# Self-attention scores from keys and queries stacked as high and low parts, with queries projected two batches ahead

## The chip, the cores and the metric

The kernel runs on one core of one Trainium2 chip. The metric is the device time of one execution in microseconds, as the median of several runs. One profiled execution gives the trace from which all rows below are read.

## What is computed

One decoder layer in float32 over 8 batches of 128 tokens with 512 channels, with a layer norm behind each of three parts: self-attention, cross-attention on a context, and a feed-forward block with rebuilt weights. The change touches the first part alone:

```
qkv = x @ w_qkv                      # 32 query heads, 8 key heads, 8 value heads of 16 channels
xq, xk = rope(xq), rope(xk)          # each key head serves 4 query heads
scores = (xq . xk) / 4, causal
out = softmax(scores) @ xv ; x = layernorm(x + out @ w_o)
```

Float32 products that must be exact enough are built from a high part, which TensorE takes in its one-pass format (`F32R`), and a low part, the rest of the subtraction: `split_product` adds high*high, high*low and low*high, three one-pass matmuls. The self-attention scores were the exception: they were plain float32 matmuls.

## The kernel before

The program is written by hand for five engines, each with its own list of instructions that it works off strictly in order; semaphores tie the lists together. There is no scheduler: the order is the order of the code.

A prologue computes the values of the cross-attention (16 `value_tile`s on TensorE, each copied out by VectorE and spilled to a DRAM scratch), rounds the weights into high and low parts, and projects batch 0. Then `self_iteration(b)` runs for b = 0 to 7 on each engine. An iteration has eight groups g = 0 to 7, one for each key head with its 4 query heads; a slot s = 8b + g is one group of one batch. For a slot:

- TensorE: `self_scores` (into bank 2 or 3), issued two groups ahead of its use
- VectorE: `mask_and_max` (four 128x128 pieces), later `inverse_sums` (a reciprocal)
- ScalarE: `exps` (four exponentials with sums), later `self_turned` (copies the turned probabilities to `pT`)
- GpSimd: `normalise` (128x512, probabilities times reciprocal)
- TensorE: `turn_probs` (four transposes), and every fourth group `self_values`

In group g TensorE issues the scores of slot s + 2, then `turn_probs` of slot s, and then work that fills the group: `self_values`, the output product of the batch before (`self_out`), the projections of the next batch (`project_q`, `project_kv`), and a share of the cross-attention keys (`key_part`, each three 512-column matmuls). VectorE's list in a group is `mask_and_max(s+2)`, `inverse_sums(s+1)`, then extras; ScalarE's is `exps(s+1)`, extras, `self_turned(s)`; GpSimd's is `normalise(s+1)`, then extras.

The scores of a batch before: the roped queries and the roped keys (repeated four times, `k_rep`) were turned by eight transposes (`turn_block`, in groups 4 to 7 of the iteration before); ScalarE copied the queries to `qT`, VectorE spread the keys into a block-diagonal tile `bd` of 128x1024 per pair of groups (`block_diagonal`, a product with a 0/1 mask). One score step is one float32 matmul of 128x512, which TensorE runs as two passes of the whole width:

```
pe.matmul(bank[2 + g % 2][:, :], qT[:, j, :],
          bd[:, j, bass.ts(g % 2, NE), :], start=True, stop=True).then_inc(scores_ready, 1)
```

DMAs are all issued by SyncE (SP), in order; in the self-attention it loads only a slice of the input (`xT_r`) and one of the key weights (`wk_r`) per batch.

Of the kernel before, what the change touches and what calls it, by code (L numbers as in the profile page):

```python
# [29 lines left out]
P = 128  # L30
NB = 8
# [17 lines left out]
C_ID, C_MASK, C_BM, C_COS, C_SIN, C_EPS, C_POW, C_ONE = 0, 128, 256, 264, 280, 296, 297, 298  # L49
C_ALL = 426  # L50
# [16 lines left out]
def decoder_layer(nc, consts_d, x_d, xT_d, ctxT_d, wk_d, wv_d, wqkv_d, wo_d, wq_d, wd_d, fw_d, fm_d, out_d, v_d):  # L67
    with ExitStack() as ctx:
# [7 lines left out]
        bmask = consts[:, C_BM:C_BM + 8]  # L76
# [26 lines left out]
        with ExitStack() as r_kv:  # L103
# [5 lines left out]
            with ExitStack() as r1:  # L109
                wqkv_h = sb("wqkv_h", [P, KT, QKV], F32R, r1)  # L110
                wqkv_l = sb("wqkv_l", [P, KT, QKV], F32R, r1)
                wqkv_r = sb("wqkv_r", [P, 2, QKV], F32, r1)
                qT = sb("qT", [P, NE, P], F32, r1)
                v_tok = sb("v_tok", [P, 2, P], F32, r1)
                v_two = sb("v_two", [P, NG, 2, HD], F32, r1)
# [40 lines left out]
            with ExitStack() as r3:  # L156
# [8 lines left out]
                bd = sb("bd", [P, NE, 8, P], F32, r3)  # L165
# [6 lines left out]
                k_rep = sb("k_rep", [P, DM], F32, r3)  # L172
                wk_r = sb("wk_r", [P, KT, P], F32, r3)
                wk_h = sb("wk_h", [P, KT, P], F32R, r3)
                wk_l = sb("wk_l", [P, KT, P], F32R, r3)
            with ExitStack() as r3:
# [40 lines left out]
        def sem(name):  # L217
# [22 lines left out]
        kv_roped, q_roped, k_rep_ready, q_tok_ready = (sem("kv_roped"), sem("q_roped"), sem("k_rep_ready"),  # L240
                                                       sem("q_tok_ready"))
        blkT_ready, qT_ready, bd_ready, v_two_ready = (sem("blkT_ready"), sem("qT_ready"), sem("bd_ready"),
                                                       sem("v_two_ready"))
# [57 lines left out]
        BLOCK_BANK = (0, 1, 0, 1)  # L301
# [102 lines left out]

        block = ctx.enter_context(nc.Block())
# [3 lines left out]
        def _(sp):  # L409
# [30 lines left out]

            x_load(0)
# [8 lines left out]
            for t in range(2 * NB):  # L450
                spill(t)
                if t % 2 == 1 and t // 2 + 2 < NE:
                    wo_load(t // 2 + 2)
# [4 lines left out]
            wk_load(1)  # L458
            for b in range(2, NB):
                x_load(b)  # L460
                wk_load(b)
# [100 lines left out]
        def _(pe):  # L562
# [7 lines left out]
            def value_part(t, k):  # L570
                h, tok, cols = t // 8, bass.ts(t // 2 % 4, P), bass.ts(t % 2, DM)
                return split_product(bank[t % 8][:, :], cT_h[h][:, k, tok], cT_l[h][:, k, tok],
                                     wv_h[:, k, cols], wv_l[:, k, cols], k == 0, k == KT - 1)

            def value_tile(t):

                pe.wait_ge(v_copied, t - 7)
# [15 lines left out]
            for t in range(8, 13):  # L593
                value_tile(t)

            def key_part(g, h, k):

                if k == 0:
# [4 lines left out]
                    elif g == 0:  # L603
                        pe.wait_ge(v_copied, 16)
# [25 lines left out]
            def early_rows(b):  # L630

                if b == 0:
                    pe.wait_ge(k_copied, 2 * NG)
                    pe.wait_ge(qT_ready, 4 * NB)
                    pe.wait_ge(bd_ready, 4 * NB)
# [18 lines left out]
            def project_kv(b):  # L654
# [3 lines left out]
                if b > 0:  # L658
                    pe.wait_ge(qT_ready, 4 * b)
                    pe.wait_ge(bd_ready, 4 * b)  # L660
# [6 lines left out]
            def project_q(b, lo, hi):  # L667
# [3 lines left out]
                if lo == 0 and b > 0:  # L671
                    pe.wait_ge(qT_ready, 4 * b - 1)
                    pe.wait_ge(bd_ready, 4 * b - 1)
# [7 lines left out]
            def turn_block(b, j):  # L681

                if j == 0:
                    pe.wait_ge(k_rep_ready, b + 1)
                    pe.wait_ge(q_tok_ready, b + 1)
                if j >= 2:
                    pe.wait_ge(qT_ready, 4 * b + j - 1)
                    pe.wait_ge(bd_ready, 4 * b + j - 1)
                to = bank[BLOCK_BANK[j]]
                pe.transpose(to[:, 0:P], q_tok[:, bass.ts(j, P)], ident)  # L690
                pe.transpose(to[:, P:2 * P], k_rep[:, bass.ts(j, P)], ident).then_inc(blkT_ready, 1)

            def self_scores(b, g):
                s, j = slot_of(b, g), g // 2
                pe.wait_ge(qT_ready, 4 * b + j + 1)
                pe.wait_ge(bd_ready, 4 * b + j + 1)
                if counted(s - 1):
                    pe.wait_ge(masked, s - 1)
                pe.matmul(bank[2 + g % 2][:, :], qT[:, j, :],  # L699
                          bd[:, j, bass.ts(g % 2, NE), :], start=True, stop=True).then_inc(scores_ready, 1)  # L700

            def turn_probs(s, g):
                pe.wait_ge(norm_done, s + 1)
                if counted(s - 1):
# [5 lines left out]
            def self_values(b, q):  # L710
# [3 lines left out]
                if q == 0:  # L714
                    if b == 0:
                        pe.wait_ge(v_copied, 15)
# [18 lines left out]
            def self_iteration(b):  # L735
                first, last = b == 0, b == NB - 1
                for g in range(8):
# [6 lines left out]
                    if g == 0 and not first:  # L744
                        self_values(b - 1, 1)
                    if g == 4:
                        self_values(b, 0)
                    if g >= 4 and not last:
                        turn_block(b + 1, g - 4)
                    if first and g < 2:  # L750
                        key_part(0, 1, 2 * g)
                        key_part(0, 1, 2 * g + 1)
                    if not last:
                        if g == 0:
                            project_q(b + 1, 0 if first else 2, KT)
                        if g == 1:
                            project_kv(b + 1)
                        for h, k in {3: ((0, 0), (0, 1), (0, 2)), 4: ((0, 3),), 5: ((1, 0), (1, 1)),
                                     6: ((1, 2), (1, 3))}.get(g, ()):
                            key_part(b + 1, h, k)  # L760
                    if g == 7 and b + 2 < NB:
                        project_q(b + 2, 0, 2)
                    if g == 1 and not first:
                        self_out(b - 1, 0, 1)
                    if g == 2 and not first:
                        self_out(b - 1, 1, NE)
# [9 lines left out]
            pe.wait_ge(v_copied, 8 + 2)  # L776
            project_kv(0)
            project_q(0, 0, KT)
            value_tile(13)
            value_tile(14)  # L780
            pe.wait_ge(consts_in, 16)
            turn_block(0, 0)
            turn_block(0, 1)
            value_tile(15)
            turn_block(0, 2)
            self_scores(0, 0)
            self_scores(0, 1)
            key_part(0, 0, 0)
            key_part(0, 0, 1)
            turn_block(0, 3)  # L790
            key_part(0, 0, 2)
            key_part(0, 0, 3)
# [280 lines left out]
        def _(act):  # L1073
# [41 lines left out]
            def q_out(g, r, first, i=0):  # L1115
                n, h, e = 8 * g + r, r // 4, r % 4
                act.wait_ge(q_ready, n + 1)
                if first:
                    act.wait_ge(blkT_ready, 4 * NB)
# [9 lines left out]
            def block_out(b, j):  # L1129
                act.wait_ge(blkT_ready, 4 * b + j + 1)  # L1130
                if counted(8 * (b - 1) + 2 * j + 2):
                    act.wait_ge(scores_ready, 8 * (b - 1) + 2 * j + 2)
                act.activation(qT[:, j, :], bank[BLOCK_BANK[j]][:, 0:P], ACT.Copy).then_inc(qT_ready, 1)  # L1133

# [21 lines left out]
            def self_iteration(b):  # L1156
                first, last = b == 0, b == NB - 1
                for g in range(8):
                    s = slot_of(b, g)
                    if not (last and g == 7):  # L1160
                        exps(s + 1, (g + 1) % 4)
                    if g == 0 and not first:
# [4 lines left out]
                    if g == 2 and first:  # L1167
                        key_out(0, 1)
                    if not last:
                        if g >= 4:  # L1170
                            block_out(b + 1, g - 4)
                        if g == 4:
                            key_out(b + 1, 0)
                        if g == 6:
                            key_out(b + 1, 1)
# [1301 lines left out]
```

## Time and profile before

| what | value |
|---|---|
| median of 3 runs | 979.21 us (978.74 to 979.47) |
| the profiled execution | 978.48 us, of which the span of the trace is 976.7 us |
| granted TensorE clock over the span | 0.998 of full speed |
| TensorE busy over the span | 948.3 us |
| first score step of batch 0 to the end of batch 7 | 58.7 to 275 us, of 976.7 |

The span is what the trace covers from its first to its last instruction; the 1.8 us beside it lie outside. Start times below are us from the span's start. PE is TensorE's matmul side and PEld its weight loads, DVE is VectorE, ACT ScalarE, POOL GpSimd, SP SyncE.

### The profile page before, as it was taken

To read this page: it belongs to the slowest core of one execution; us is meant where nothing else is said; L and a number is where in the kernel's file an instruction comes from. 1 tells how busy PE (TensorE), PEld (TensorE's weight loads), DVE (VectorE), ACT (ScalarE), POOL (GpSimd) and SP (SyncE) were. 2 spreads that over 40 slices of the span, in tenths; PEclk is the share of its full clock that TensorE was granted. 3 is DMA by queue.
4 is the path that set the end of the run, shared out by engine and by line. 5 is a ranking of instruction groups with operands and counts; after the bars stand their busy time and mean duration, and the time that the engine had idled before them with its cause. 6 is when DMAs were issued, how large, how long until landed. Compare 5 with 4: busy or idle time off the path is not lost.

```text
span 976.7 us, 15915 instructions
## 1 busy us (share of the span) xinstructions
PE 948.3 (97%) x4686; PEld 756.7 (77%) x4686; DVE 654.1 (67%) x2147; ACT 557.8 (57%) x1693; POOL 519.8 (53%) x501
## 2 busy tenths in 40 slices
PE   7999999999999999999999999999999999999996
PEld 5876666666568887888888888888877888888885
DVE  5656777667745756565756666575689798766657
ACT  4137676776854465565565556556565555555535
POOL 1025555555516746565555656555345768878423
PEclk9999999999999999999999999999999999999999
DMA  6740000000213224242332324233132333222102
GB/s 236 224 141 22 23 23 22 12 22 23 87 38 98 60 83 129 75 136 88 108 120 61 120 87 129 84 105 101 53 131 87 129 130 116 100 83 91 44 0 87
DMA packets 78259, 85.65 MB, mean 88 GB/s; under 512 B 4576, under 2 KB 55904, under 8 KB 78176
## 3 DMA queue, kind: packets, MB, share of 16 engines
q1 hardware_dynamic: 78016, 84.38, 26.8%
q8 instruction: 39, 0.64, 0.3%
q14 instruction: 44, 0.36, 0.1%
q10 hardware_dynamic: 160, 0.26, 0.1%
HBM read 78.34 MB, written 6.29 MB: 87 GB/s over the span
## 4 chain that ended last, share of the span: by engine, by line
PE 85%; DVE 4%; issue 4%; ACT 3%; POOL 3%; DMA 0%; POOLq 0%; DVEq 0%; ACTq 0%
PE bank L564 17%; PE bank L566 16%; PE bank L565 16%; PE bank L813 5%; PE bank L872 4%; PE bank L875 4%; PE bank L874 4%; PE bank L699 3%; PE bank L1031 3%; PE bank L1033 3%; PE bank L1032 3%; PE bank L823 2%; PE bank L707 2%; PE bank L722 2%; POOL prob L1544 1%
## 5 line engine op out<-in xcount | busy, mean ns | idle before, releaser
L1544 POOL TENSOR_TENSOR prob<-prob,rinv 128x512 f32<-128x512 f32 x128 | 138.5, 1082 | 294.0 <-DVE rinv L1908 294.0
L1138 ACT ACTIVATE prob<-prob,nmax 128x128 f32<-128x128 f32 x512 | 198.6, 395 | 5.7 <-DVE nmax L1900 5.6
L1900 DVE CUSTOM_DVE_ANT_0 prob<-bank,consts 128x128 f32<-128x128 f32 x512 | 117.5, 285 | 36.9 <-issue 36.7
L564 PE MATMUL bank<-wd_h,aT_h 128*128 128x512 f32 x256 | 101.1, 395 | 3.4 <-DVE aT_l L2041 2.8
L2048 DVE TENSOR_TENSOR xs<-bank,xs 128x512 f32<-128x512 f32 x64 | 44.0, 688 | 87.9 <-PE bank L566 87.9
L566 PE MATMUL bank<-wd_h,aT_l 128*128 128x512 f32 x256 | 99.8, 390 | 0.0
L565 PE MATMUL bank<-wd_l,aT_h 128*128 128x512 f32 x256 | 99.7, 389 | 0.0
L1138 ACT ACTIVATION_READ_ACCUMULATOR prob<-prob,nmax 128x1 f32 x512 | 99.2, 194 | 0.0
L1221 ACT ACTIVATE aT_h<-bank 128x512 fp32r<-128x512 f32 x64 | 38.1, 596 | 85.5 <-PE bank L566 83.6
L2041 DVE TENSOR_TENSOR aT_l<-bank,aT_h 128x512 fp32r<-128x512 f32 x64 | 44.0, 688 | 38.0 <-ACT aT_h L1221 35.8
L813 PE MATMUL bank<-kT,qc 128*128 128x128 f32 x512 | 67.4, 275 | 0.0
L699 PE MATMUL bank<-bd,qT 128*128 128x512 f32 x128 | 65.1, 591 | 0.0
L707 PEld LDWEIGHTS bank<-consts,prob 128*128 128x128 f32 x256 | 30.3, 140 | 43.5 <-issue 22.1
L813 PEld LDWEIGHTS bank<-kT,qc 128*128 128x128 f32 x512 | 63.1, 192 | 1.0
L1592 POOL TENSOR_TENSOR cw<-cw,cm 128x384 f32<-128x384 f32 x56 | 61.2, 1092 | 4.1 <-DMA cm<-fm_dram 3.5
L1147 ACT ACTIVATE pT<-bank 128x512 f32<-128x512 f32 x64 | 37.9, 592 | 39.0 <-PE bank L707 21.8
L564 PEld LDWEIGHTS bank<-wd_h,aT_h 128*128 128x128 f32 x256 | 48.0, 188 | 15.5 <-DVE aT_l L2041 5.6
L1644 POOL TENSOR_TENSOR fw<-fw,fm 128x1024 f32<-128x1024 f32 x21 | 55.2, 2631 | 8.4 <-DMA fm<-fm_dram 6.5
L2272 DVE TENSOR_TENSOR xs<-bank,xs 128x512 f32<-128x512 f32 x56 | 37.7, 687 | 30.8 <-PE bank L566 30.8
L566 PEld LDWEIGHTS bank<-wd_h,aT_l 128*128 128x128 f32 x256 | 48.0, 188 | 10.5
L565 PEld LDWEIGHTS bank<-wd_l,aT_h 128*128 128x128 f32 x256 | 48.1, 188 | 10.0
L1890 DVE TENSOR_TENSOR bd<-bank,consts 128x1024 f32<-128x1024 f32 x32 | 38.8, 1216 | 15.6 <-ACT qT L1133 15.5
(213 smaller groups left out, 2714.3 us busy)
## 6 DMA issues: line engine op xcount, KB each, us to landing
cw<-fw_dram SPq DMA_DIRECT2D x56, 192.0 KB, 2.8
cm<-fm_dram SPq DMA_DIRECT2D x56, 192.0 KB, 2.9
fw<-fw_dram SPq DMA_DIRECT2D x21, 512.0 KB, 3.9
fm<-fm_dram SPq DMA_DIRECT2D x21, 512.0 KB, 4.8
wd_r<-wd_dram SPq DMA_DIRECT2D x32, 256.0 KB, 4.7
wraw<-wq_dram SPq DMA_DIRECT2D x12, 512.0 KB, 4.4
v_scratch<-v_st SPq DMA_DIRECT2D x16, 256.0 KB, 2.9
v_r<-v_scratch SPq DMA_DIRECT2D x16, 256.0 KB, 3.5
```

Of the source, the lines that this page charges most:

```text
L564: pe.matmul(out, lh, rh, start=first, stop=False)
L565: pe.matmul(out, lh, rl, start=False, stop=False)
L566: return pe.matmul(out, ll, rh, start=False, stop=last)
L699: pe.matmul(bank[2 + g % 2][:, :], qT[:, j, :], bd[:, j, bass.ts(g % 2, NE), :], start=True, stop=True).then_inc(scores_ready, 1)
L707: mm = pe.transpose(bank[4 + g % 2][:, bass.ts(e, P)], prob[:, g % 4, e, :], ident)
L813: mm = pe.matmul(bank[1 + b % 2][:, bass.ts(e, P)], qc[:, e, bass.ts(b, P)], kT[:, g, bass.ts(b, P)], start=(e == 0), stop=(e == NE - 1), ...
L1138: a = act.activation(prob[:, i, e, :], prob[:, i, e, :], ACT.Exp, bias=nmax[:, i, e:e + 1], scale=-1.0, accum_out=rsum[:, i, e:e + 1])
L1544: pool.tensor_tensor(prob[:, i], prob[:, i], bcast(rinv[:, i, :], P, True), ALU.mult)\
L1592: pool.tensor_tensor(cw[:, :, :], cw[:, :, :], cm[:, :, :], ALU.subtract).then_inc(co_sub, 1)
L1644: pool.tensor_tensor(fw[:, m, :], fw[:, m, :], fm[:, m, :], ALU.subtract).then_inc(fd_ready[m], 1)
L1900: m = dve.tensor_tensor_reduce(prob[:, i, e, :], score_bank[:, bass.ts(e, P)], cmask, -scale, 3.4e38, ALU.add, ALU.min, nmax[:, i, e:e + 1])
L2041: dve.tensor_tensor(aT_l[:, :], bank[5][:, :], aT_h[:, :].bitcast(F32), ALU.subtract)\
```

## The change

The queries and the single copy of the keys (`k_tok`, no repetition) are turned by four transposes and one (`turn_queries`, `turn_keys`). ScalarE rounds the turned rows to high parts `qk_h`, VectorE subtracts to low parts `qk_l`. SP writes both to a DRAM scratch (`q_spill`, `k_spill`: four DMAs of 64 partitions and 128 KB, four of 128 partitions and 64 KB) and reads them back in a stacked form (`q_stack`: four DMAs of 32 partitions and 256 KB into `qS`; `k_stack`: two DMAs of 64 partitions and 256 KB into `bd`). In `qS` and `bd` the 128 partitions hold, for two heads, high and low queries against high and low keys, so that a single one-pass matmul of 256 columns adds all parts for two heads. A score step is now two such matmuls, each with its own stationary block. `qS` and `bd` exist twice, and the empty blocks of `bd` are cleared once in the prologue (`clear`, on GpSimd).

To give this way through DRAM time, queries, keys and values of batch b + 2 are projected in iteration b (before: b + 1), and the filling work is dealt out anew over the groups. The prologue projects batches 0 and 1, between value tiles whose banks are dealt out anew (`value_bank`).

```
-                pe.matmul(bank[2 + g % 2][:, :], qT[:, j, :],
-                          bd[:, j, bass.ts(g % 2, NE), :], start=True, stop=True).then_inc(scores_ready, 1)
+                pe.wait_ge(q_stacked, 64 * (b + 1))
+                pe.wait_ge(k_stacked, 32 * (b + 1))
...
+                for i in range(2):
+                    a = 2 * (g % 2) + i
+                    mm = pe.matmul(bank[2 + g % 2][:, bass.ts(i, 2 * P)], qS[b % 2][:, 4 * a + j, :],
+                                   bd[b % 2][:, g, :, :].rearrange("p h t -> p (h t)"), start=True, stop=True,
+                                   skip_group_check=True)
+                mm.then_inc(scores_ready, 1)
...
+            def q_stack(n):
+                sp.wait_ge(q_spilled, 64 * (n + 1))
+                if n >= 2:
+                    sp.wait_ge(scores_ready, 8 * (n - 1))
+                for hp in range(2):
+                    for r in range(2):
+                        at = 64 * hp + 32 * r
+                        sp.dma_start(qS[n % 2][at:at + 32, :, :].rearrange("p s t -> p (s t)").bitcast(F32),
+                                     q_d[hp].rearrange("l (d a) x -> (l d) (a x)", a=4)).then_inc(q_stacked, 16)
+            def k_stack(n):
+                sp.wait_ge(k_spilled, 64 * (n + 1))
...
+                for hp in range(2):
+                    sp.dma_start(bd[n % 2][64 * hp:64 * hp + 64, :, hp, :].bitcast(F32),
+                                 k_d.rearrange("l r (d g) t -> (l r d) g t", g=NG)).then_inc(k_stacked, 16)
... SP's list, once per batch
+            for b in range(NB - 1):
+                for l in range(2):
+                    q_spill(b + 1, l)
...
+                q_stack(b + 1)
+                for l in range(2):
+                    k_spill(b + 1, l)
+                if b + 3 < NB:
+                    x_load(b + 3)
+                k_stack(b + 1)
+                if b + 2 < NB:
+                    wk_load(b + 2)
... TensorE's self_iteration
+                    if g < 2:
+                        key_part(b, 1, 2 + g)
+                    if b + 2 < NB:
+                        if g == 2:
+                            project_q(b + 2, 0, 1)
+                        if g == 3:
+                            project_q(b + 2, 1, KT)
+                        if g == 6:
+                            project_kv(b + 2)
+                            turn_queries(b + 2)
... ScalarE's and VectorE's
+                    if g == 0 and not last:
+                        qk_round(b + 1, 1)
+                    if g == 7 and b + 2 < NB:
+                        qk_round(b + 2, 0)
-                        if g >= 4:
-                            block_diagonal(b + 1, g - 4)
+                        if g == 0:
+                            qk_rest(b + 1, 1)
+                    if b + 2 < NB:
+                        if g == 4:
+                            rope_q(b + 2)
+                        if g == 7:
+                            rope_kv(b + 2)
+                            qk_rest(b + 2, 0)
```

TensorE, group 0 of an iteration in the middle of the loop, before: scores (`bd,qT`), `turn_probs`, `self_values`, then the second half of the next batch's query projection.

```order
L699 MATMUL bank<-bd,qT 128x512
L707 MATMUL bank<-consts,prob 128x128 x4
L722 MATMUL bank<-pT,v_two 32x512 x4
L564 MATMUL bank<-wqkv_h,xT_h 128x512
L565 MATMUL bank<-wqkv_l,xT_h 128x512
L566 MATMUL bank<-wqkv_h,xT_l 128x512
...
L699 MATMUL bank<-bd,qT 128x512
```

The same place now, up to the next group's scores.

```order
L774 MATMUL bank<-bd,qS 128x256 x2
L786 MATMUL bank<-consts,prob 128x128 x4
L761 MATMUL bank<-consts,k_tok 128x128
L801 MATMUL bank<-pT,v_two 32x512 x4
L641 MATMUL bank<-cT_h,wk_h 128x512
L642 MATMUL bank<-cT_l,wk_h 128x512
L643 MATMUL bank<-cT_h,wk_l 128x512
L774 MATMUL bank<-bd,qS 128x256 x2
```

The scores are two matmuls of half the width, the keys' transpose stands ahead of `self_values`, and one key part of the cross-attention has taken the place of six projection matmuls.

SP's list for one batch in the middle of the loop, before, with the semaphores that each waits for.

```order
L423 DMA xT_r<-xT_dram 128x512 [waits x_l_ready]
L428 DMA wk_r<-wk_dram 128x512 [waits wk_l_ready]
```

SP's list for one batch now; rows left out repeat the row above them.

```order
L463 DMA q_scratch<-qk_h 64x512 [waits q_stacked,qk_h_ready]
...
L463 DMA q_scratch<-qk_l 64x512 [waits qk_l_ready]
...
L484 DMA qS<-q_scratch 32x2048 [waits scores_ready,q_spilled]
L484 DMA qS<-q_scratch 32x2048 x3
L474 DMA k_scratch<-qk_h 128x128 [waits k_stacked,qk_h_ready]
...
L474 DMA k_scratch<-qk_l 128x128 [waits qk_l_ready]
...
L436 DMA xT_r<-xT_dram 128x512 [waits x_l_ready]
L495 DMA bd<-k_scratch 64x8x128 [waits scores_ready,k_spilled]
L495 DMA bd<-k_scratch 64x8x128
L441 DMA wk_r<-wk_dram 128x512 [waits wk_l_ready]
```

Fourteen DMAs were added to the two, and three waits of the new ones are for other DMAs (`q_spilled`, `k_spilled`, and the order behind them).

VectorE, the last group of an iteration, before: the reciprocal is followed by the block-diagonal spread.

```order
L1908 RECIPROCAL rinv<-rsum 128x4 [waits norm_done,exp_done]
L1890 TENSOR_TENSOR bd<-bank,consts 128x1024 [waits scores_ready,qT_ready]
L1898 MEMSET gate_mark 128x1 [waits pT_ready,scores_ready]
```

The same place now: the rotation of the keys two batches ahead, and the low part of the queries.

```order
L2019 RECIPROCAL rinv<-rsum 128x4 [waits norm_done,exp_done]
L1966 TENSOR_TENSOR rope<-bank,consts 128x128 [waits v_two_ready,k_tok_ready,kv_ready]
L1967 TENSOR_TENSOR rope<-bank,consts 128x64
L1968 TENSOR_TENSOR rope<-bank,consts 128x64
L1979 COPY v_tok<-bank 128x128
L1983 TENSOR_TENSOR k_tok<-rope 128x128 [waits qk_turned,kv_roped]
L2002 TENSOR_TENSOR qk_l<-bank,qk_h 128x512 [waits q_spilled,qk_h_ready]
L2009 MEMSET gate_mark 128x1 [waits pT_ready,scores_ready]
```

The four spreads per batch (groups 4 to 7) have gone; in their place the last group has six smaller instructions ahead of the next `mask_and_max`.

## Rows read from the trace of the kernel before

**Rows 1.** The page: shares of the chain that ended last, by engine.
```profile
PE 85%; DVE 4%; issue 4%; ACT 3%; POOL 3%; DMA 0%; POOLq 0%; DVEq 0%; ACTq 0%
```

**Rows 2.** Timeline of TensorE, batch 2: start, duration, instruction, [idle before it].
```profile
118.83 1.02 PE L699 MATMUL bank<-bd,qT 128*128 128x512 f32 x2
...
122.02 0.40 PE L564 MATMUL bank<-wqkv_h,xT_h 128*128 128x512 f32 x1
...
122.71 1.02 PE L699 MATMUL bank<-bd,qT 128*128 128x512 f32 x2
...
124.24 0.28 PE L566 MATMUL bank<-wqkv_h,xT_l 128*128 128x256 f32 x1
124.36 0.28 PE L564 MATMUL bank<-wqkv_h,xT_h 128*128 128x256 f32 x1
...
143.53 0.66 PE L707 MATMUL bank<-consts,prob 128*128 128x128 f32 x4 [0.47 <-POOL prob L1544]
...
145.62 1.02 PE L699 MATMUL bank<-bd,qT 128*128 128x512 f32 x2
```

**Rows 3.** The chain that ended last, batch 2: start, us, what.
```profile
119.00 0.86 PE bank L699 x2
119.85 0.44 PE bank L707 x4
```

**Rows 4.** Timeline of VectorE, ScalarE and GpSimd in the same batch.
```profile
123.77 0.29 DVE L1900 CUSTOM_DVE_ANT_0 prob<-bank,consts 128x128 f32<-128x128 f32 x1 [1.10 <-issue]
...
124.62 0.17 DVE L1908 RECIPROCAL rinv<-rsum 128x4 f32<-128x4 f32 x1
...
124.87 1.04 POOL L1544 TENSOR_TENSOR prob<-prob,rinv 128x512 f32<-128x512 f32 x1 [2.83 <-DVE rinv L1908]
...
142.44 1.04 POOL L1544 TENSOR_TENSOR prob<-prob,rinv 128x512 f32<-128x512 f32 x1 [1.30 <-DVE rinv L1908]
142.73 0.39 ACT L1138 ACTIVATE prob<-prob,nmax 128x128 f32<-128x128 f32 x1
...
144.27 0.58 ACT L1147 ACTIVATE pT<-bank 128x512 f32<-128x512 f32 x1
144.40 0.18 DVE L1908 RECIPROCAL rinv<-rsum 128x4 f32<-128x4 f32 x1
```

**Rows 5.** The page: the block-diagonal spread (count, busy, mean ns, idle before).
```profile
L1890 DVE TENSOR_TENSOR bd<-bank,consts 128x1024 f32<-128x1024 f32 x32 | 38.8, 1216 | 15.6 <-ACT qT L1133 15.5
```

**Rows 6.** DMA issues: size of each and median us from issue to landing.
```profile
wd_r<-wd_dram SPq DMA_DIRECT2D x32, 256.0 KB, 4.7
v_scratch<-v_st SPq DMA_DIRECT2D x16, 256.0 KB, 2.9
v_r<-v_scratch SPq DMA_DIRECT2D x16, 256.0 KB, 3.5
...
xs<-x_dram SPq DMA_DIRECT2D x1, 2048.0 KB, 8.9
...
out<-xs SPq DMA_DIRECT2D x6, 256.0 KB, 2.0
...
out<-xs SPq DMA_DIRECT2D x2, 128.0 KB, 2.5
```

**Rows 7.** Timeline of SP: one issue.
```profile
127.85 0.33 SPq L428 DMA_DIRECT2D wk_r<-wk_dram  x1
```

**Rows 8.** Timeline of TensorE: first scores in batches 1, 6, 7, and what follows batch 7.
```profile
92.00 1.02 PE L699 MATMUL bank<-bd,qT 128*128 128x512 f32 x2
...
226.03 1.02 PE L699 MATMUL bank<-bd,qT 128*128 128x512 f32 x2
...
250.95 1.02 PE L699 MATMUL bank<-bd,qT 128*128 128x512 f32 x2
...
275.11 0.48 PE L564 MATMUL bank<-xnT_h,wq_h 128*128 128x512 f32 x1
```

**Rows 9.** The page: a group of weight loads (count, busy, mean ns, idle before).
```profile
L565 PEld LDWEIGHTS bank<-wd_l,aT_h 128*128 128x128 f32 x256 | 48.1, 188 | 10.0
```

More of the change, by code:

```diff
@@ L743, in self_iteration @@
                     turn_probs(s, g)
-                    if g == 0 and not first:
-                        self_values(b - 1, 1)
+                    if g == 0:
+                        if not last:
+                            turn_keys(b + 1)
+                        if not first:
+                            self_values(b - 1, 1)
+                    if g == 1 and not first:
+                        self_out(b - 1, 0, 2)
+                    if g == 2 and not first:
+                        self_out(b - 1, 2, NE)
                     if g == 4:
                         self_values(b, 0)
[L748 to L752, printed above, removed]
-                    if not last:
[L754 to L759, printed above, removed]
-                            key_part(b + 1, h, k)
[L761 to L766, printed above, removed]
+                    if g < 2:
[8 more added lines that the diff above has]
+                            turn_queries(b + 2)
+                    if not last:
+                        for h, k in {4: ((0, 0),), 5: ((0, 1), (0, 2), (0, 3)), 7: ((1, 0), (1, 1))}.get(g, ()):
+                            key_part(b + 1, h, k)
                     if last:
@@ L1166, in self_iteration @@
                     self_turned(b, g)
-                    if g == 2 and first:
-                        key_out(0, 1)
-                    if not last:
-                        if g >= 4:
[L1171 to L1175, printed above, removed]
+                    if g == 2:
+                        key_out(b, 1)
+                    if g == 6 and not last:
+                        key_out(b + 1, 0)
                     if last:
@@ L1603, in self_iteration @@
                         normalise(slot_of(b, g) + 1, (g + 1) % 4)
-                    if g == 1 and not last:
-                        wk_round(b + 1)
-                        wk_rest(b + 1)
-                    if g == 2 and not first:
+                    if g == 1 and not first:
                         values_twice(b)
+                    if not last:
+                        if g == 2:
+                            wk_round(b + 1)
+                        if g == 3:
+                            wk_rest(b + 1)
                     if g == 4 and not first:
```

306 lines of the change are left out of this document (188 added, 118 removed).

## Prediction

> **What bounds the kernel now.** I read the profile's page first: TensorE is busy for 948.3 of 976.7 us and holds 85% of the chain that ended last [rows 1]. Busy time alone would not decide it, so I went on to the timeline of one batch in the middle of the self-attention, the only part that the change touches. From the first scores of batch 2 to those of batch 3 it is 145.62 - 118.83 = 26.8 us, and in it TensorE idles for 0.47 us, once, for a normalised probability tile [rows 2]. So here the bound is TensorE's list of work, and what is taken off it is gained until something else ends last.
>
> The work of one batch can be added up from row spacings (a matmul's duration overlaps the next one's). Scores take 0.86 each and the four transposes of `turn_probs` 0.44 [rows 3]. A one-pass 512-column matmul takes (122.71 - 122.02)/3 = 0.23, a 256-column one 0.12 [rows 2]. The first group, 118.83 to 122.71, is 3.88 = 0.86 + 0.44 + six 512-column matmuls (1.38) + `self_values`, which leaves 1.2 for the last. A batch is then 8 x 0.86 + 8 x 0.44 + 2 x 1.2 + 48 x 0.23 (12 for queries, 24 for keys of the cross-attention, 12 for the output) + 12 x 0.12 + eight transposes at 0.11 (a quarter of 0.44) = 26.1. With the stall that is 26.6 of 26.8: the list explains the period.
>
> **TensorE's part of the change.** A score step is no longer two passes over 512 columns, but two one-pass matmuls of 256, the second against another stationary block. The nearest rows are the key-value projection's 256-column matmuls, each with a weight load of its own: 0.12 apart [rows 2], so 0.24 for a step. Nothing in that row is cheaper for lack of a load, so I take it; the upper bound is 0.86, no gain. Per batch that is 8 x 0.62 = 5.0 off. Five transposes stand for eight: 0.3 off, of which I count 0.1, since each break between transposes and one-pass matmuls costs some. New list: 26.1 - 5.1 = 21.0 per batch.
>
> **What ends next.** Now the chain of the softmax has to keep up, group by group. From rows: scores end 0.40 after their start (0.12 + the 0.28 of the second), VectorE starts its mask 0.04 after a matmul's end (122.71 + 1.02 against 123.77), needs 0.85 until its reciprocal, GpSimd starts 0.25 after that and takes 1.04, and TensorE starts 0.05 later (142.44 + 1.04 against 143.53) [rows 2, 4]. As VectorE's list puts the mask of slot s + 1 ahead of the reciprocal of slot s, scores in one group release `turn_probs` in the next, which stands 0.24 behind that group's scores. So two groups cannot stand closer than 0.44 + 0.85 + 0.25 + 1.09 - 0.24 = 2.39 us. By the same prices the new groups hold 2.77, 2.75, 2.75, 2.75, 2.57, 2.75, 2.65 and 2.06 us of TensorE work: only the last is too short, and costs 0.33.
>
> A second stall comes in group 0. There ScalarE's copy of the last batch's heads waits for `self_values`, and the exponentials of group 2 stand behind it: `self_values` ends 0.24 + 0.33 + 0.44 + 0.2 (key transpose) + 1.2 = 2.4 after the group's start, two copies of 0.49 follow, then exponentials until the reciprocal (144.40 - 142.73 = 1.67), 0.25 and 1.09: 6.4 [rows 4]. `turn_probs` of group 2 would be ready at 2.77 + 0.33 + 2.75 + 0.24 = 6.1. Stall 0.3. The period becomes 21.0 + 0.33 + 0.3 = 21.7, 5.1 less than 26.8.
>
> Costed at nothing, with their cover: VectorE loses four spreads of 1.2 per batch [rows 5] and gets low parts of about 0.9; its extra work in the last group (some 1.6) lies between a reciprocal and a mask that wait for ScalarE and TensorE, and would cost up to its length without that. ScalarE changes four small copies for one of 0.5 and one of 0.25, behind exponentials that take 1.54 per group (142.73 to 144.27) [rows 4]; with the 0.49 copy its list fills 2.0 of a group. GpSimd's list is as long as before; two clears stand in the prologue, while TensorE works on value tiles.
>
> **The way through DRAM.** None of the rows shows a write followed by a read in this place, so I bound it by landings [rows 6]. Take 0 as the first scores of an iteration; the scores of the next batch are due in group 6, at 17.0 with the two stalls. The low queries are ready at about 1.0 (last group's VectorE list). Issues cost 0.33 each [rows 7]. Spill: 1.4 for two issues, 2.5 for a landing of 64 partitions: 3.9. Stack, four issues and 4.7 (the `wd_r` loads, also four of 256 KB in a row): 9.6. The key spills are issued behind the stack, at 5.3 to 6.3, and land at 9.2 by the 2.9 row, at 10 to 11 behind the stack's bytes. The key stack: 11.5 + 3.5 = 15. Two us of room, so nothing is paid in the likeliest case. Bounds: with 2.0 per landing it ends at 12, with 4.7 throughout at 19, two past due. What waits behind it on SP are the next loads of `xT_r` and `wk_r`, which TensorE needs most of an iteration later.
>
> A rule of the Trainium skill speaks against this part. The Trainium skill, "SBUF — State Buffer", section on the DMA port swizzle, says that partitions 0 to 63 or 64 to 127 reach no more ports than 32 of them, half of what 128 reach, with half the bandwidth. The trace has one row that agrees in kind: 128 KB from 64 partitions land in 2.5, twice as much from 128 in 2.0 [rows 6]. By that rule both stacks move at half rate. My sum goes by the rows above; what the rule makes of the time is the first rival.
>
> **The sum.** Span by stretch [rows 8]. Batches 1 to 5 (92.00 to 226.03, 134.0): 5 x 5.1 = 25.5 off. Batch 6 (24.9 now) has no projections left, several of its groups fall to the 2.39 limit, about 21.0: 3.9 off. Batch 7 (250.95 to 275.11, 24.2) is held up by layer-norm and cross-attention work on all engines; six score steps at 0.62 are 3.7, two key parts come in (1.4), and I take 2 off. Ahead of 92.00: batch 0 saves about 6 on scores, but the projections of two batches stand there, batch 0's first three groups hold only some 1.5 of TensorE work against the 2.39 limit (2.7 lost), `key_part` waits once for its only bank (0.8), and the spills of batch 1 queue behind the 2 MB load of `xs`, which takes 8.9 to land (2 lost). I count 1 off. Together 32.4: the profiled execution's 978.5 gives 946.1. It ran 0.7 below the median of the runs, so **947**.
>
> **Rivals.**
> - *The stacked rows come late* (what the port rule above would do, or any slower hop). TensorE then waits in group 6 of every batch for `qS` or `bd`. With half rate on the stacks, 1 MB at half of the 2048 KB in 8.9 us is about 9 in place of 4.7 for the first hop; partly covered, the end moves to 17 to 19.5. Each us past 17 costs one per batch, for six batches: up to 15, **950 to 962**. For it: SP works its list in order, so the hops add up. Against it: 2 us of room by rows.
> - *Weight loads limit the scores.* A load of 128x128 has a duration of 0.19 [rows 9]; if two loads in a row could not overlap, a step is 0.38: 64 x 0.14 = 9 more, **956**. Against it: the 0.12 spacing, loads included [rows 2].
> - *The softmax lists hold tighter than added up*, through waits between four engines that I have not seen: half a us more in each batch's group chain twice over, 6 to 7 us, **953**.
> - *No change.* If scores kept the two-pass price, or the 3.35 us of a group were the softmax chain's and not TensorE's, **975 to 979**. Against it: VectorE idles 1.10 before the mask, GpSimd 2.83 before a tile, both for TensorE in the end [rows 4].
> - *Slower.* Three hops in series stand before each batch's scores, with 4.7 us until and between their issues, and a lead of 17; every us past it is paid in six batches. The 32 us are used up when the last row lands at 17 + 5.4 = 22.4, that is at 5.9 us per hop. Such landings are seen only behind 2 MB (8.9); at 8.9 a hop the end is at 31.4, 14 past due, and the time about **1030**. Against it: the queue is nearly empty in this stretch, and rows of such sizes say 2.0 to 4.7.
>
> **How the numbers follow.** Likeliest, 0.55: hidden round trip, 947, by itself 938 to 952 (no stall at all, and a prologue without its losses, gives 938). Late rows 0.25, weight loads 0.07, tighter lists 0.08, no change 0.02, slower 0.03. The range takes in the first four and leaves out the ends of late rows with loads together: 936 to 962. A measurement of this kernel tells 0.2% from no change; faster by more than that 0.95, within it 0.02, slower 0.03.
>
> **What would show it.** `bd,qS` matmuls 0.12 apart, and turns of probabilities 0.24 to 0.3 behind them; a period near 21.7 between the first scores of batches 1 to 5; idle of 0.3 on TensorE before `turn_probs` in groups 0 and 2, released by GpSimd, and none before scores; the last `bd` landing some 15 us behind an iteration's start. A wait of TensorE for a DMA in group 6 would show the first rival, spacings of 0.19 the second, GpSimd-released idle in most groups the third. I am wrong if the period stays over 24.

## The result

The changed kernel takes 956.66 us (median of 4 runs, 955.93 to 957.25) where the kernel before took 978.98 in the same session (978.28 to 979.47): a ratio of 0.977, with a 95% interval of 0.9755 to 0.9789. It is faster, inside the range, but 22.3 us were gained where 32.4 were forecast. The likeliest case was not what happened; the first rival was.

The profiled execution took 957.03 us with a span of 955.2, against 976.7 before. Of the chain that ended last TensorE's share fell from 85% [rows 1]:

```profile
PE 75%; DVE 7%; issue 7%; POOL 4%; ACT 4%; DMA 3%; SPq 1%; POOLq 0%; DVEq 0%; ACTq 0%
```

"issue", DMA and SP's queue now hold 11% together. That is no measure of what was lost: the kernel with both edits (below), in which TensorE waits for no stacked row, has nearly the same shares.

```profile
PE 74%; DVE 7%; issue 6%; POOL 4%; ACT 4%; DMA 3%; SPq 1%; POOLq 0%; DVEq 0%; ACTq 0%
```

What was lost shows in TensorE's timeline. First the start of iteration 0, the first scores of batch 1 (issued in group 6 of iteration 0), and the starts of iterations 1, 6 and 7, to be held against [rows 8]:

```profile
70.62 0.40 PE L774 MATMUL bank<-bd,qS 128*128 128x256 f32 x2
...
90.98 0.77 PE L774 MATMUL bank<-bd,qS 128*128 128x256 f32 x2 [5.41 <-issue]
...
97.21 0.40 PE L774 MATMUL bank<-bd,qS 128*128 128x256 f32 x2
...
210.14 0.40 PE L774 MATMUL bank<-bd,qS 128*128 128x256 f32 x2
...
232.05 0.39 PE L774 MATMUL bank<-bd,qS 128*128 128x256 f32 x2
```

TensorE stood 5.41 us before the first scores of batch 1, and the profile names nothing that it waited for ("issue"). In the code a wait for the stacked rows stands there (`q_stacked`, `k_stacked`); that it is this wait is shown by the first experiment, in which it goes. So iteration 1 starts 5.2 us later than before, at 97.21 in place of 92.00. From there to batch 6 it is 112.9 us where it was 134.0 [rows 8]. Next, one batch in the middle. The row at 115.49 holds the first scores of batch 2, the one at 137.36 those of batch 3; iteration 2 runs from 120.16 to 142.05:

```profile
115.49 0.47 PE L774 MATMUL bank<-bd,qS 128*128 128x256 f32 x2 [1.07 <-issue]
...
120.16 0.40 PE L774 MATMUL bank<-bd,qS 128*128 128x256 f32 x2
120.74 0.66 PE L786 MATMUL bank<-consts,prob 128*128 128x128 f32 x4 [0.18 <-POOL prob L1636]
...
126.12 0.40 PE L774 MATMUL bank<-bd,qS 128*128 128x256 f32 x2
126.57 0.65 PE L786 MATMUL bank<-consts,prob 128*128 128x128 f32 x4
...
129.13 0.40 PE L774 MATMUL bank<-bd,qS 128*128 128x256 f32 x2
129.36 0.60 PE L786 MATMUL bank<-consts,prob 128*128 128x128 f32 x4
...
137.36 0.48 PE L774 MATMUL bank<-bd,qS 128*128 128x256 f32 x2
...
142.05 0.40 PE L774 MATMUL bank<-bd,qS 128*128 128x256 f32 x2
```

Two things are to be seen. A score step is as short as forecast: from 129.13 to the transposes at 129.36 it is 0.23. And the period is 142.05 - 120.16 = 21.9 in a batch that hardly waits for its rows, while the one ahead of it, with a wait of 1.07, took 120.16 - 97.21 = 22.95. Such waits stand in other batches too: 0.53 at 159.78, 1.97 at 183.60, 0.74 at 227.46. SP's timeline of the same batch shows what stands ahead of the rows:

```profile
119.56 1.11 SPq L463 DMA_DIRECT2D q_scratch<-qk_h  x2
121.47 1.08 SPq L463 DMA_DIRECT2D q_scratch<-qk_l  x2
124.35 1.72 SPq L484 DMA_DIRECT2D qS<-q_scratch  x4
126.17 0.84 SPq L474 DMA_DIRECT2D k_scratch<-qk_h  x2
127.05 1.01 SPq L474 DMA_DIRECT2D k_scratch<-qk_l  x2
...
132.37 1.23 SPq L495 DMA_DIRECT2D bd<-k_scratch  x2
```

The key stack is issued 132.37 - 120.16 = 12.2 us behind the iteration's start, when the key spills have landed, and the scores that need it start 5.0 later, at 17.2. By the forecast they were due at 17.0. The landings of the whole run, in the view of DMA issues (size of each, median us to landing):

```profile
qS<-q_scratch SPq DMA_DIRECT2D x32, 256.0 KB, 4.4
wd_r<-wd_dram SPq DMA_DIRECT2D x32, 256.0 KB, 4.9
...
bd<-k_scratch SPq DMA_DIRECT2D x16, 256.0 KB, 4.1
...
k_scratch<-qk_h SPq DMA_DIRECT2D x16, 64.0 KB, 4.8
k_scratch<-qk_l SPq DMA_DIRECT2D x16, 64.0 KB, 4.4
```

The smallest transfers here, 64 KB of keys, land as late as the stacks of 256 KB, or later. They stand behind 1 MB of query stack.

One more cost came with the long wait. The view by stretches of time around it (busy time and count of each engine, then the granted clock, DMA share and GB/s):

```profile
85.00:91.00 6.00, 0.59 (x4) 0.19 (x2) 0.00 (x0) 1.21 (x7) 0.52 (x1) 0.72 0.56 152
91.00:92.50 1.50, 1.50 (x7) 1.50 (x8) 0.71 (x8) 0.00 (x0) 0.00 (x0) 0.50 0.00 0
92.50:94.00 1.50, 1.50 (x9) 1.50 (x9) 0.31 (x5) 1.36 (x5) 1.04 (x1) 0.50 0.00 0
```

Behind 5.4 us in which TensorE did nothing, its granted clock was 0.50 (1.2 of 2.4 GHz) for over 3 us. Groups 6 and 7 of batch 0 took 97.21 - 90.98 = 6.2, against 142.05 - 137.36 = 4.7 for the same work in batch 2.

### The profile page after: what moved, and what is told of

The parts are those of the page before. It is cut to its first block, busy times and chain, and to the rows that moved or that the text cites. A ratio compares the mean times of both kernels' runs of the same rounds, so it can differ in the third digit from the quotient of the medians.

```text
span 955.2 us, 15914 instructions
## 1 busy us (share of the span) xinstructions
PE 912.7 (96%) x4662; PEld 751.0 (79%) x4662; DVE 621.3 (65%) x2131; ACT 555.4 (58%) x1677; POOL 525.3 (55%) x503
## 4 chain that ended last, share of the span: by engine, by line
PE 75%; DVE 7%; issue 7%; POOL 4%; ACT 4%; DMA 3%; SPq 1%; POOLq 0%; DVEq 0%; ACTq 0%
PE bank L641 14%; PE bank L643 14%; PE bank L642 14%; PE bank L898 5%; PE bank L960 4%; PE bank L959 4%; PE bank L957 4%; PE bank L1116 3%; PE bank L1118 3%; PE bank L1117 3%; PE bank L908 2%; POOL prob L1636 2%; PE bank L786 2%; ACT prob L1228 2%; DVE prob L2011 1%
## 5 line engine op out<-in xcount | busy, mean ns | idle before, releaser
L786 PE MATMUL bank<-consts,prob 128*128 128x128 f32 x256 | 40.6, 282 | 8.2 <-POOL prob L1636 7.9
L2158 DVE TENSOR_TENSOR pT_l<-bank,pT_h 128x512 fp32r<-128x512 f32 x64 | 43.5, 680 | 2.7 <-ACT pT_h L1307 2.7
L642 PE MATMUL bank<-w_l,hT_h 128*128 128x512 f32 x112 | 43.6, 389 | 0.0
```

The costliest lines, as they stand in the source:

```text
L642: pe.matmul(out, lh, rl, start=False, stop=False)
L786: mm = pe.transpose(bank[4 + g % 2][:, bass.ts(e, P)], prob[:, g % 4, e, :], ident)
```

## The experiments

Three theories about the missing 10 us were to be told apart: the stacked rows come late because of what stands ahead of them on SP's queue (theory A), stacks that write half of the partitions are slow in themselves, or the softmax's lists are tighter than added up. Nine kernels were run. Times are medians, and ratios go by the kernel before on the same chip (979.5 to 979.7 there).

### The load of xs behind batch 1's stacks

```diff
-            sp.wait_ge(wv_l_ready, KT)
-            sp.wait_ge(ctx_l_ready, 2 * KT)
-            sp.dma_start(xs[:, :, :], x_d.rearrange("b p m -> p b m")).then_inc(res_in, 16)
             for b in range(NB - 1):
...
                 if b + 2 < NB:
                     wk_load(b + 2)
+                if b == 0:
+                    sp.wait_ge(wv_l_ready, KT)
+                    sp.wait_ge(ctx_l_ready, 2 * KT)
+                    sp.dma_start(xs[:, :, :], x_d.rearrange("b p m -> p b m")).then_inc(res_in, 16)
```

> Only the 2 MB load of xs moves, from ahead of batch 1's query spills to behind its key stack. Theory A (the gain that is missing is TensorE's wait for stacked rows, and in batch 0 it is the load of xs that makes them late): the wait of 5.4 us before the first scores of batch 1 shrinks to under 1, the slower clock behind it goes too (groups 6 and 7 took 6.2 there against 4.7 in batch 2), so 5.5 to 7 us off the changed kernel: about 950. Rival B (four hops in series are too long for batch 0's groups, whatever is ahead of them): the wait stays over 3, 2 us off at most: 955. Rival C (something else than DMA holds the first scores): nothing moves, 957. The waits in the later batches stay in all three.

Measured: 947.89 us, ratio 0.968 (0.966 to 0.969), some 9 us off the changed kernel. The start of iteration 0, the first scores of batch 1 and the start of iteration 1:

```profile
72.16 0.40 PE L775 MATMUL bank<-bd,qS 128*128 128x256 f32 x2
...
86.89 0.40 PE L775 MATMUL bank<-bd,qS 128*128 128x256 f32 x2
...
91.49 0.40 PE L775 MATMUL bank<-bd,qS 128*128 128x256 f32 x2
```

The wait before batch 1's scores is gone altogether, and iteration 0 takes 19.33 in place of 26.59. The 7.3 are the wait of 5.4 and 1.9 more; 1.6 of these lie in groups 6 and 7, which take 4.6 at a granted clock of 1.00 here and took 6.2 behind the wait. Elsewhere this profile, of the slowest of the four runs (949.95), gains nothing on balance: iteration 0 starts 1.5 later, and iterations 1 to 6 are 1.5 shorter, with waits of 1.08 in iteration 2 and 0.60 in iteration 6. So which of the later batches wait differs between the two profiles, though the edit does not touch them.

### Key spills ahead of the query stack

```diff
-                q_stack(b + 1)
                 for l in range(2):
                     k_spill(b + 1, l)
+                q_stack(b + 1)
```

> Only the order of issues on SP changes: the key spills of a batch go ahead of its query stack in place of behind it. Theory A (the hops of the keys stand in series behind the query stack's issues and bytes): the key stack is issued some 5 us earlier in a batch, the waits before scores in batches 1 to 6 (1.1, 0.1, 0.5, 2.0, 0.2 and 0.7, some 4 together) vanish, and the one of 5.4 in batch 0 falls to about 1, since the key spills no longer wait for the query spills that land behind xs: 8 to 10 us off the changed kernel, 947 to 949. Rival B (rows land late because stacks that write half of the partitions are slow themselves): the query stack is last, its landing is late by about as much, under 2 us off: 955. Rival C (batches are held by the softmax's lists, and the waits before scores only take the place of others): the waits vanish, waits before turn_probs grow by as much, under 2 us off in batches 1 to 6.

Measured: 950.38 us, ratio 0.970 (0.9685 to 0.971), 6 to 7 us off. In the view of DMA issues of this kernel:

```profile
bd<-k_scratch SPq DMA_DIRECT2D x16, 256.0 KB, 7.2
...
k_scratch<-qk_h SPq DMA_DIRECT2D x16, 64.0 KB, 1.9
k_scratch<-qk_l SPq DMA_DIRECT2D x16, 64.0 KB, 1.6
```

The key spills land in 1.9 and 1.6 where they took 4.8 and 4.4: it was the query stack's bytes ahead of them. The key stack is now the one that lands late behind its issue (7.2), but it is issued 5 us earlier. Batches 1 to 5 wait for no row any more, and all take 21.84 or 21.85. So the same stacks, over the same partitions, come in time when the order is changed: slow stacks alone are not the cause of these waits, and neither is the softmax, as nothing took the place of the waits. In batch 0 I was wrong, as the query spills still stand behind xs there: the wait fell to 2.67 and not to 1, and with slow clock behind it iteration 0 took 23.62, so the time is 1.4 above the expected range.

```profile
87.95 0.77 PE L774 MATMUL bank<-bd,qS 128*128 128x256 f32 x2 [2.67 <-issue]
```

### Both

> xs behind batch 1's key stack, and key spills ahead of query stacks. Theory A: no wait of TensorE for stacked rows anywhere, batches 1 to 5 at 21.9 each (as the ones in the changed kernel that hardly waited: 21.85 and 21.89), batch 0 some 6.5 shorter than in the changed kernel: 10 to 11 off, 946 to 947, what was forecast for the change. Rival B (slow stacks): 949 to 953 with waits left in most batches. Rival C (softmax lists): 950, periods over 22.3 with idle before turn_probs.

Measured: **944.48 us**, ratio 0.964 (0.963 to 0.965). It beats both kernels, and is 2.5 under the forecast for the change. TensorE waits for no stacked row. The starts of iterations 0, 1, 2, 6 and 7:

```profile
69.77 0.40 PE L775 MATMUL bank<-bd,qS 128*128 128x256 f32 x2
...
89.09 0.40 PE L775 MATMUL bank<-bd,qS 128*128 128x256 f32 x2
...
110.95 0.40 PE L775 MATMUL bank<-bd,qS 128*128 128x256 f32 x2
...
198.34 0.40 PE L775 MATMUL bank<-bd,qS 128*128 128x256 f32 x2
...
219.26 0.40 PE L775 MATMUL bank<-bd,qS 128*128 128x256 f32 x2
```

Every period from 89.09 to 198.34 is 21.84 to 21.86. SP's timeline of batch 2, which starts at 110.95:

```profile
113.42 1.03 SPq L474 DMA_DIRECT2D k_scratch<-qk_h  x2
114.89 0.80 SPq L474 DMA_DIRECT2D k_scratch<-qk_l  x2
115.79 1.76 SPq L484 DMA_DIRECT2D qS<-q_scratch  x4
...
118.12 1.24 SPq L495 DMA_DIRECT2D bd<-k_scratch  x2
```

The key stack goes out 7.2 us behind the start and not 12.2. The short hop of the keys, which has a second hop behind it, now runs while SP waits for the query spills anyway.

### Key stacks held back to group 5

With both edits, the key stacks of batches 2 to 7 wait for the scores of group 5:

```diff
-                    sp.wait_ge(scores_ready, 8 * (n - 1))
+                    sp.wait_ge(scores_ready, 8 * (n - 1) + 8)
```

> The kernel with both edits (944.5), but the key stack of batches 2 to 7 is issued only when the scores of group 5 are done, some 14.8 us behind an iteration's start in place of 7.2. It lands 5.0 later (132.37 to 137.36 in the changed kernel), at 19.8, and the scores of group 6 are due at 17.0: a wait of about 2.7 in each of six batches. Theory A (a late row is paid one for one): six periods of 24.5 to 24.7, 16 us in all, 959 to 962. Rival (something absorbs it, as the softmax's lists catch up meanwhile and the stalls in groups 0, 7 and of batch 6 vanish): under 10, below 955. Rival (a wait of this length also costs granted clock, as in the kernel with the keys first, where one of 2.67 came with a batch 4.3 longer): 4.3 each, 968 to 971.

Measured: 969.38 us, ratio 0.989 (0.987 to 0.991): 24.9 above the kernel with both edits. The six waits are 2.59 to 2.97 long, 16.4 together, and the six iterations with them grew by 22.5. The time is that of the expectation's last rival, but not every batch pays its 4.3: the batches are of two kinds. Three of the stretches behind the waits (the number behind the five engines is the granted clock):

```profile
161.70:166.50 4.80, 4.75 (x35) 4.50 (x36) 2.67 (x24) 3.79 (x14) 1.61 (x2) 1.00 0.00 0
186.40:192.70 6.30, 6.27 (x35) 6.03 (x36) 2.90 (x25) 4.42 (x16) 1.86 (x2) 0.73 0.09 20
212.20:218.30 6.10, 6.02 (x35) 5.79 (x36) 2.67 (x24) 4.34 (x16) 1.61 (x2) 0.76 0.02 4
```

Where the clock stayed at 1.00 (waits of 2.62 and 2.59) the periods were 24.51 and 24.49, which is 21.85 plus the wait. Where it fell to a mean of 0.73 to 0.76 (waits of 2.97, 2.76 and 2.70) they were 26.39, 26.23 and 25.56. So a late row is paid one for one, and in three of these five batches 1.0 to 1.6 more in clock (in the sixth, batch 6, a wait of 2.77 came with 1.8 more).

### Scores issued twice

With both edits, each score matmul a second time:

```diff
-                for i in range(2):
+                for i in (0, 1, 0, 1):
```

> The kernel with both edits (944.5), with each of the two score matmuls of a step issued twice, the second time over the same result: 0.24 us more on TensorE per step, nothing else changed. Theory A (without the late rows TensorE's list is the bound, save in groups 7 and 0, where the softmax chain is): a batch grows by 0.24 in six or seven of its eight groups, so the period goes from 21.85 to 23.3 to 23.6, and with batches 0, 6 and 7, where more groups are short, 10 to 12 us in all: 954 to 957. Rival C (the softmax's lists set the period): the period stays under 22.2 and the time under 947.

Measured: 955.1 us, ratio 0.975 (0.974 to 0.976), 10.6 above. The time is in the expected range, but the period is not, as the starts of two iterations show:

```profile
92.52 0.63 PE L775 MATMUL bank<-bd,qS 128*128 128x256 f32 x4
...
115.40 0.63 PE L775 MATMUL bank<-bd,qS 128*128 128x256 f32 x4
```

It is 22.88, 1.03 more than 21.85, where 1.92 were added per batch, 0.24 in each group. Groups 3, 4, 5 and 7 grew by 0.22 to 0.24 each, group 6 by 0.04, groups 0 to 2 by 0.08 together. Where a group hardly grew, the second scores fill a wait that is there without them: `turn_probs` of group 6 stands 0.38 behind its scores in the kernel with both edits, where 0.24 is the length of a score step. Some of the time's rise is no part of this: in its profile iteration 0 starts 2.3 later than in the one with both edits, 1.8 of it ahead of any score. So TensorE's list is the bound in half of the groups, and in groups 0 to 2 and 6 the softmax chain holds part of the time. Both theories hold a part.

### Clears of the key stacks on ScalarE

With both edits, the two clears of `bd` leave GpSimd:

```diff
+            act.wait_ge(wqkv_l_ready, KT)
+            for n in range(2):
+                act.activation(bd[n][:, :, :, :].rearrange("p g h t -> p (g h) t"), bcast(ident, 2 * NG, False),
+                               ACT.Copy, scale=0.0).then_inc(bd_cleared, 1)
...
-            def clear(n):
-                pool.tensor_tensor(bd[n][:, :, :, :].rearrange("p g h t -> p (g h) t"), zero, zero, ALU.subtract)\
-                    .then_inc(bd_cleared, 1)
...
-            clear(0)
...
-            clear(1)
```

> As the kernel with both edits, and the two clears of the key stacks go from GpSimd to ScalarE, which idles from 31.9 to 41.4. In the changed kernel a subtraction of VectorE that takes 0.68 alone took 3.10 and 2.30 beside the two clears, and TensorE waited 1.65 for the value copies behind it. Theory: those subtractions go back to 0.7, the wait of 1.65 goes, and iteration 0 starts 1.5 to 2 earlier: 1 to 2 us below the kernel with both edits. Rival: the start of iteration 0 is held by the chain of rope, turns, copies and stacks or by the value spills, and what is won before 40 us is lost before 70: within 0.5 of the kernel with both edits.

Measured: 943.83 us, ratio 0.964 (0.962 to 0.965), not to be told from the kernel with both edits. The subtraction beside the first clear did get short; first VectorE's row in the changed kernel, then in this one:

```profile
33.03 3.10 DVE L1956 TENSOR_TENSOR wo_l<-wo_r,wo_h 128x512 fp32r<-128x512 f32 x1
```

```profile
32.10 0.68 DVE L1953 TENSOR_TENSOR wo_l<-wo_r,wo_h 128x512 fp32r<-128x512 f32 x1
```

But TensorE still waits for the value copies, 1.34 us (1.38 in the kernel with both edits):

```profile
32.54 0.47 PE L642 MATMUL bank<-wqkv_h,xT_h 128*128 128x512 f32 x1 [1.34 <-DVE v_st L1935]
```

The copies that it waits for stand ahead of the subtraction on VectorE, not behind it, so there was nothing to win. The rival had the outcome right; its own reason, a chain that holds the start of iteration 0, was not tested. Costing the clears at nothing was right in the sum.

### Turned probabilities ahead of the heads

With both edits, on ScalarE in group 0:

```diff
-                    if g == 0 and not first:
-                        heads_round(b - 1)
                     if last and g == 7:
                         q_out(0, 1, True, 1)
                     self_turned(b, g)
+                    if g == 0 and not first:
+                        heads_round(b - 1)
```

> The kernel with both edits (944.5), and in group 0 ScalarE copies the turned probabilities ahead of the last batch's heads, for which it idles 0.75 (to 113.35), so that the exponentials behind start 0.48 earlier. Theory (the stall forecast for group 2 is there, small: turn_probs of groups 1 and 2 stand 0.32 and 0.46 behind their scores in place of 0.24, because of that idle time): both go to 0.24, the period from 21.85 to 21.55, 7 batches: 2 us, 942 to 943. Rival (these gaps come from VectorE's or GpSimd's lists, which hold the reciprocal or the tile anyway): period 21.8 to 21.85, within 0.5 of 944.5.

Measured: 947.53 us, ratio 0.967 (0.966 to 0.9685): 3 us slower. ScalarE's copy of the turned probabilities waits for the same `self_values`, which still read the buffer that it writes, and the heads, which now stand behind that copy, come 0.57 later in the iteration (2.97 behind its start, not 2.40); TensorE waits for them in group 1:

```profile
114.45 0.60 ACT L1238 ACTIVATE pT<-bank 128x512 f32<-128x512 f32 x1 [0.81 <-PE bank L802]
```

```profile
116.32 0.50 PE L642 MATMUL bank<-wo_h,oT_h 128*128 128x512 f32 x1 [0.28 <-DVE oT_l L2024]
```

The period went to 22.14. My expectation missed that wait; the idle time of ScalarE there cannot be had by this swap.

### Half of the partitions, or half of the columns

With both edits, the 2 MB of xs in two loads of 1 MB, the second behind the first's landing (one run each, so without an interval):

```diff
-                    sp.dma_start(xs[:, :, :], x_d.rearrange("b p m -> p b m")).then_inc(res_in, 16)
+                    sp.dma_start(xs[0:64, :, :], x_d.rearrange("b p m -> p b m")[0:64]).then_inc(res_in, 16)
+                    sp.wait_ge(res_in, 16)
+                    sp.dma_start(xs[64:128, :, :], x_d.rearrange("b p m -> p b m")[64:128]).then_inc(res_in, 16)
...
-                dve.wait_ge(res_in, 16)
+                dve.wait_ge(res_in, 32)
```

> The kernel with both edits, with the 2 MB load of xs in two loads of 1 MB, one behind the other: first partitions 0 to 63, then 64 to 127. It measures the rule on half of the partitions by itself. By the rule, half the ports: each 1 MB takes about as long as the 2 MB over all partitions, 8 to 9 us (9.0 there). Rival (the load is limited elsewhere, as by its rows of 2 KB or by the DMA engines): 4.5 to 5.5 each, the same as the kernel with halves of the columns. The time itself may rise by up to 4 us, since SP waits between the two loads and the spills of batch 2 stand behind.

The control has `xs[:, 0:4, :]` and `xs[:, 4:8, :]` in place of the two halves.

> The control of the kernel with halves of the partitions: two loads of 1 MB, one behind the other, each over 128 partitions and half of the batches, in rows of 2 KB too. Both theories: 4.5 to 5.5 us each.

Measured, in the view of DMA issues: halves of the partitions, then halves of the columns, then the whole load in the kernel with both edits.

```profile
xs<-x_dram SPq DMA_DIRECT2D x2, 1024.0 KB, 8.2
```

```profile
xs<-x_dram SPq DMA_DIRECT2D x2, 1024.0 KB, 6.2
```

```profile
xs<-x_dram SPq DMA_DIRECT2D x1, 2048.0 KB, 9.0
```

1 MB into 64 partitions takes 8.2, nearly as long as 2 MB into 128, and 2.0 more than 1 MB into 128. So half of the partitions cost time here: 8.2 lies in the 8 to 9 expected for half rate, though it is not twice 6.2, as the control was 0.7 above my range. The times are 951.43 and 945.09: in the first, the spills of batch 2 stand behind the longer loads, and TensorE waits 3.89 for the rows and then has a granted clock of 0.50 for some 6 us, which makes that iteration 28.6 long in place of 21.85.

The Trainium skill, "SBUF — State Buffer", says in the section on the DMA port swizzle that 64 partitions on one side reach half of the ports. The pair of loads agrees in kind.

## Why the prediction was right and wrong

**The sum by stretch** (starts from [rows 8] and the rows above, the last stretch from the spans):

| Stretch | before | forecast off | off, changed kernel | off, both edits |
|---|---|---|---|---|
| ahead of batch 1 | 92.0 | 1 | -5.2 | 2.9 |
| batches 1 to 5 | 134.0 | 25.5 | 21.1 | 24.8 |
| batch 6 | 24.9 | 3.9 | 3.0 | 4.0 |
| batch 7 and behind | 725.8 | 2 | 2.6 | 2.7 |
| sum | 976.7 | 32.4 | 21.5 | 34.4 |

The difference between the last two columns, 12.9, is what the two moves on SP's list give back. Some 12.0 of it are what late rows cost: 7.3 within batch 0, 3.7 in batches 1 to 5 and 1.0 in batch 6. The other 0.9 lies ahead of iteration 0, where profiles differ by as much anyway.

**The step that failed** is the way through DRAM: "Two us of room, so nothing is paid in the likeliest case". The rows were to be there at 15 and came at 17.2 in the batch shown, and at 183.60 - 164.46 = 19.1 in batch 4, the latest of batches 1 to 6. Hop by hop, from the start at 120.16: low queries 1.3 (forecast 1.0); spills landed 4.2 (3.9); key spills issued at 6.0 to 7.9 (5.3 to 6.3), as an issue took 0.42 to 0.62 and not the 0.33 of a plain load [rows 7]; landed 12.2 (10 to 11, and the sum goes on from 11.5); key stack 5.0 (3.5). The largest error is the last: I took the 3.5 of a `v_r` load by itself [rows 6], where a second issue, 0.62 behind the first, and a landing of 4.1 stand. Two readings beside it were loose too. By the forecast's own 4.7 us of issues and three landings of 2.0, the lower bound is 10.7 and not 12. And the 2.5 us for 128 KB from 64 partitions [rows 6] are no row on half of the partitions alone, as ScalarE's queue wrote the other 64 partitions of the same tile at the same time (both from 972.3).

**The second error** lies ahead of batch 1. I had seen that the spills queue behind xs, and charged 2. With xs and a series of hops it was 5.4, and 1.9 more, most of it at the clock of 0.50 behind it, which stood nowhere in the sum.

**The first rival** (950 to 962) named the place and the time. Its ground, stacks at half rate, was at most a part: the query stacks land in 4.4 against 4.9 for `wd_r`, also four in a row over all partitions, and the order of hops alone ends the waits in batches 1 to 5. The key stack's slower landing may owe something to its half partitions, as the pair of xs loads suggests; how much was not measured. "For six batches" was wrong: most was paid once, in batch 0, so that its time was met is in part luck.

**What held.** The other rivals are out: a period of 21.9 leaves neither "no change" nor "slower". A score step went from 0.86 to 0.24; weight loads in a row do not limit it, so that rival is out. Groups 3 to 6 take 2.77, 2.57, 2.74 and 2.66 with both edits (TensorE's work there was forecast as 2.75, 2.57, 2.75, 2.65). The two stalls are there and add up: `turn_probs` in group 0 stands 0.58 behind its scores in place of 0.24 (0.34 lost, 0.33 forecast), and in groups 1 and 2 together 0.3 are lost (0.3 forecast), so the period is 21.85 against 21.7. "Tighter lists" took 0.15 per batch, not half a us; it lies in groups 6 and 7, where `turn_probs` stands 0.38 and 0.32 behind its scores with both edits. In batch 0 `turn_probs` of groups 1 to 3 stands 1.16, 1.06 and 0.78 behind its scores, which is 2.3 lost (with both edits; 2.7 forecast), and `key_part` waits 0.78 (0.8).

**What was not foreseen**: the projection of batch 0, brought ahead of the value work, makes TensorE wait 1.65 at 33.48 for value copies, which the trace of before does not have there; and VectorE's subtractions at 3.10 beside GpSimd's clears, which cost nothing in the end.

## What to carry to other kernels

When a change hangs a chain of DMAs on one in-order queue, add it up hop by hop with the issue times of those very shapes and with the bytes that stand ahead of each hop; here 64 KB behind 1 MB landed almost 3 us later than ahead of it. Send the short hop that has a successor first and the bulk last, and look at what large load precedes the chain's first use. Room of 2 us on a chain of 15 was no room here, and the price of a miss was the wait and, in some batches, slower clock behind it.

## What the runs showed of the hardware

- The granted clock behind an idle TensorE: 0.50 for 3 us behind a wait of 5.4, and for some 6 us behind one of 3.89; with waits of 2.6 to 3.0 it stayed at 1.00 behind some (2.59 and 2.62) and fell to 0.50 behind others (2.67, 2.70, 2.76, 2.97).
- A VectorE subtraction of two tiles in SBUF took 3.10 in place of 0.68 while GpSimd cleared a tile for 3.6 us. The Trainium skill, "SBUF — State Buffer", says in the section "Who interferes with whom" that such an instruction with two inputs there contends with one of GpSimd that reads SBUF. The two rows agree.
- 64 KB landed in 1.6 to 1.9 when issued ahead of 1 MB and in 4.4 to 4.8 behind it (medians); 1 MB landed in 6.2 over 128 partitions and in 8.2 over 64, in one run each.
